# First attention of a vision tower: fetches of 48 data rows, constant key rows written once, expert weights split in four pieces

### What is the reference?

```python
h = tok(x, W)                                   # patches, rfft, projection
# attention 0: H = 8, HD = 8, T = 1024, causal
qkv = layernorm(h) @ w_qkv + b_qkv
att = einsum('bhqd,bhkd->bhqk', q, k) / sqrt(HD)
att = softmax(where(causal, att, -inf))
h = h + einsum('bhqk,bhkd->bhqd', att, v) @ w_proj + b_proj
# experts: E = 16, K = 2, F = 128
z = layernorm(h)
gate_logits = z @ gate_w + gate_b               # top 2, softmax
hid = relu(einsum('bsh,ehf->bsef', z, w1) + b1)
y = z + sum over the chosen 2 of (einsum('bsef,efh->bseh', hid, w2) + b2)
h = h + layernorm(y) * gamma + beta
# attention 1 (4 heads, not causal), slice attention
```

### What does the change do?

The stack and the fetches of attention 0 hold 48 rows (SR) instead of 51. The constant rows of the keys are no longer stored to the stack; a new step "fill" writes them once into `ks`, in six small transfers, after the second token load. The keys of both images are stored on GpSimd's queue (before, those of image 0 alone). The experts' first weights are split in four pieces at steps 0, 2, 4 and 6 of image 1, and VectorE's small tables at its step 11; before, both stood at step 13 of image 0.

```diff
--- before.py
+++ after.py
@@ -424,7 +424,8 @@
         pickq = sb("pickq", [P, heads // 2, 3, P], BF16)
         ones3 = sb("ones3", [P, 1])
         s_pick, ex_ready, ex_act, ex_dve = sem("pick"), sem("ex_ready"), sem("ex_act"), sem("ex_dve")
-    stack = nc.dram_tensor(f"{name}_stack", [NB, 2, 2, R, heads, T // 2], BF16, kind="Internal").ap()
+    SR = 6 * hd if PACK == 2 else R
+    stack = nc.dram_tensor(f"{name}_stack", [NB, 2, 2, SR, heads, T // 2], BF16, kind="Internal").ap()
 
     s_const, s_fill, s_zero = sem("const"), sem("fill"), sem("zero")
     bias_added, v_set = sem("bias_added"), sem("v_set")
@@ -449,14 +450,15 @@
 
             wait_stored(sp, b, half)
             if b == 0 and half == (1 if EXPAND else 0):
-                sp.wait_ge(s_fill, 32 * NB)
                 if PACK == 2:
                     sp.wait_ge(s_zero, 4)
+                else:
+                    sp.wait_ge(s_fill, 32 * NB)
             for a in range(PACK):
                 q_rows = stack[b, half, 0].rearrange("r (t a) x -> a r t x", a=PACK)[a]
                 k_rows = stack[b, half, 1].rearrange("r (t a) x -> a r t x", a=PACK)[a]
-                sp.dma_start(qs[b][64 * a:64 * a + R, half], q_rows).then_inc(stack_read[b][half], 16)
-                sp.dma_start(ks[b][64 * a:64 * a + R, half, 0:heads].rearrange("p (t a) x -> p t a x", a=PACK)[:, :, a],
+                sp.dma_start(qs[b][64 * a:64 * a + SR, half], q_rows).then_inc(stack_read[b][half], 16)
+                sp.dma_start(ks[b][64 * a:64 * a + SR, half, 0:heads].rearrange("p (t a) x -> p t a x", a=PACK)[:, :, a],
                              k_rows).then_inc(stack_read[b][half], 16)
 
         def send_rows(k):
@@ -476,12 +478,22 @@
                     sp.dma_start(pickq[:], io["pickq"]).then_inc(s_pick, 16)
                     sp.dma_start(ones3[:], io["ones3"]).then_inc(s_pick, 16)
 
-                for side in range(2):
+                for side in range(0 if PACK == 2 else 2):
                     for i in range(NB):
                         sp.dma_start(stack[i, :, side, 6 * hd:R].rearrange("f r h x -> f (r h) x"),
                                      io["mfill"][side].rearrange("r h (f x) -> f (r h) x", f=2)).then_inc(s_fill, 16)
+            elif what == "fill":
+
+                sp.wait_ge(s_zero, 4)
+                for i in range(NB):
+                    for half in range(2):
+                        if not expanded_here(i, half):
+                            for a in range(PACK):
+                                rows = ks[i][64 * a + SR:64 * a + R, half].rearrange("p (t a) x -> p a t x", a=PACK)
+                                sp.dma_start(rows[:, a], io["mfill"][1][:, 0:heads // PACK, 0:T // 2])\
+                                  .then_inc(s_fill, 16)
             elif what == "stack":
-                for side in range(1 if POOL_STORES and b == 0 else 2):
+                for side in range(1 if POOL_STORES else 2):
                     store(sp, b, arg, side, stack_written[arg])
             elif what == "fetch":
                 fetch(b, arg)
@@ -514,9 +526,12 @@
         if expanded_here(b, half):
             eng.wait_ge(ex_ready, heads)
             return
-        if POOL_STORES and half:
-            eng.wait_ge(keys_written[half], 48)
-        eng.wait_ge(stack_written[half], 96 * (b + 1) - (0 if not EXPAND else 48 if half else 96))
+        if POOL_STORES:
+            stored = b + 1 - (1 if expanded_here(0, half) else 0)
+            eng.wait_ge(keys_written[half], 48 * stored)
+            eng.wait_ge(stack_written[half], 48 * stored)
+        else:
+            eng.wait_ge(stack_written[half], 96 * (b + 1))
 
     def expand_plan(u):
 
@@ -535,7 +550,7 @@
         def step(what, b, arg):
             if what == "ln" and 4 in arg[1]:
                 norm.pool_ln(pool, item + b, arg[0])
-            elif what == "stack" and POOL_STORES and b == 0:
+            elif what == "stack" and POOL_STORES:
                 store(pool, b, arg, 1, keys_written[arg])
             elif what == "parts" and arg[1] == "pool":
                 split_qk(pool, b, arg[0])
@@ -640,6 +655,8 @@
                         pe.wait_ge(ex_dve, 3 * u + 3)
                         fetched.append((b, half, h0))
                 elif (b, half) not in fetched:
+                    if PACK == 2 and not any(not expanded_here(*seen[0:2]) for seen in fetched):
+                        pe.wait_ge(s_fill, 16 * PACK * 3)
                     pe.wait_ge(stack_read[b][half], 16 * 2 * PACK)
                     fetched.append((b, half))
             r = pe.matmul(out[:, 0:w], qs[b][0:K, qt // QT, hh // PACK, P * (qt % QT):P * (qt % QT) + P],
@@ -964,11 +981,11 @@
         def step(what, b, arg):
             if what == "weights":
 
-                pool.wait_ge(s_const, NCONST)
                 pool.wait_ge(s_w1, 16)
-                split3(pool, w1f[:], [w1p[0][:], w1p[1][:], w1p[2][:]], w1r[:], w1_split, 0)
-                pool.tensor_copy(w1p[2][64:128], w1p[0][64:128]).then_inc(w1_split, 1)
-                pool.wait_ge(w1_split, 6)
+                e4 = slice(4 * arg, 4 * arg + 4)
+                split3(pool, w1f[:, e4], [w1p[k][:, e4] for k in range(3)], w1r[:, e4], w1_split, 6 * arg)
+                pool.tensor_copy(w1p[2][64:128, e4], w1p[0][64:128, e4]).then_inc(w1_split, 1)
+                pool.wait_ge(w1_split, 6 * arg + 6)
             elif what == "ln" and 4 in arg[1]:
                 norm.pool_ln(pool, item + b, arg[0])
             elif what == "yln":
@@ -1069,7 +1086,7 @@
                 if s == 0:
                     pe.wait_ge(gt_kept, b + 1)
                     if b == 0:
-                        pe.wait_ge(w1_split, 6)
+                        pe.wait_ge(w1_split, 24)
                         pe.wait_ge(s_w2, 32)
                         for free in banks_free:
                             pe.wait_ge(*free)
@@ -1126,7 +1143,7 @@
                 dve.tensor_tensor(yw[:, p % 2, :], yb[:, p % 2, :], ws[:, p % 2, :], ALU.mult).then_inc(yw_done, 1)
 
         def step(what, b, arg):
-            if what == "weights":
+            if what == "tables":
                 dve.wait_ge(s_const, NCONST)
                 split3(dve, b2f[:], [b2p[:, k] for k in range(3)], b2r[:], w_split, 0)
                 split3(dve, gwf[:], [gwp[:, k] for k in range(3)], gwr[:], w_split, 5)
@@ -1661,6 +1678,7 @@
     put("tok", 0, "load")
     put("attn0", 0, "loads")
     put("tok", 1, "load")
+    put("attn0", 0, "fill")
     put("tok", 0, ("halves", 0), ("halves", 1), "join")
     for stage in range(5):
         put("attn0", 0, ("ln", (0, (stage,))), ("ln", (1, (stage,))))
@@ -1683,11 +1701,12 @@
            (9, "attn0", 1, ("qk", 0), ("parts", (0, "pool")), ("stack", 0)), (10, "attn0", 1, ("xt", 1)),
            (11, "attn0", 1, ("fetch", 0), ("qk", 1), ("parts", (1, "pool")), ("stack", 1)),
            (12, "attn0", 1, "v", "v_add", "bias"), (13, "attn0", 1, ("fetch", 1)), (6, "attn0", 0, ("sec", 0)),
-           (13, "moe", 0, "weights"), (10, "attn0", 0, ("sec", 1)), (17, "attn1", 0, "loads"),
+           (10, "attn0", 0, ("sec", 1)), (17, "attn1", 0, "loads"),
            (18, "attn0", 0, ("sec", 2))])
     spread("attn0", 1, A, closing("attn0", 0, 2, 3, 4) + opening(0,
            (5, 5, 7, 8, 9), 10, 10, 13, 14, 15, 14, 17, 18, 19, 24) + [(9, "attn0", 1, ("sec", 0)),
-           (10, "attn0", 1, ("sec", 1)), (18, "attn0", 1, ("sec", 2))])
+           (10, "attn0", 1, ("sec", 1)), (18, "attn0", 1, ("sec", 2)), (11, "moe", 0, "tables")]
+           + [(2 * c, "moe", 0, ("weights", c)) for c in range(4)])
     put("attn0", 1, "finish")
     spread("moe", 0, 32, closing("attn0", 1, 2, 3, 5) + opening(1,
            (5, 6, 7, 7, 7), 8, 9, 12, 13, 15, 15, 18, 20, 23, 26) + [(10, "attn1", 0, "consts"),
```

### What does the profiler show before the change?

The page is one execution under the profiler, slowest core; times in us unless marked ns, Lnnn a source line. Parts: engine busy times, 40 slices in busy tenths (PEclk is TensorE's granted clock), DMA queues, the critical chain, the costliest instruction groups (busy, mean ns, idle before and its releaser), DMA issues.

```text
span 577.1 us, 7881 instructions; the slowest of 8 cores (569.8 to 577.1 us)
## 1 busy us (share of the span) xinstructions
PE 478.0 (83%) x2880; PEld 196.3 (34%) x2880; DVE 369.4 (64%) x768; ACT 277.0 (48%) x547; POOL 140.5 (24%) x123
## 2 busy tenths in 40 slices
PE   8778788926999989979797796779899988858986
PEld 4232333412444333323233231232334322324443
DVE  3355699697889932439628768548877842658621
ACT  0131125732766788656454333236565698444421
POOL 8140001293000300163443212212013030173300
PEclk9886999976999999989898979778999999979999
DMA  7511220232100000000031400021330000000000
GB/s 225 189 42 63 89 81 2 56 102 71 32 2 3 2 1 1 2 1 2 0 61 52 112 0 1 1 55 57 76 92 3 0 2 1 1 0 1 2 18 19
DMA packets 18378, 21.90 MB, mean 38 GB/s; under 512 B 7165, under 2 KB 16045, under 8 KB 17700
## 3 DMA queue, kind: packets, MB, share of 16 engines
q1 hardware_dynamic: 18196, 21.01, 13.1%
q0 software_dynamic: 144, 0.39, 0.3%
HBM read 15.22 MB, written 6.32 MB: 37 GB/s over the span
## 4 chain that ended last, share of the span: by engine, by line
PE 46%; DVE 28%; ACT 7%; issue 6%; DMA 5%; SPq 4%; POOL 3%; ACTq 0%; DVEq 0%; POOLq 0%
DVE attn_mxp L793 10%; PE banks L669 8%; PE banks L645 7%; PE banks L683 6%; PE banks L1079 3%; ACT attn_probs L572 3%; PE banks L1028 3%; DMA attn_ks<-attn_stack 2%; PE banks L246 2%; PE banks L1499 2%; PE banks L1409 2%; SPq L510 2%; DMA tok_x<-tok_x_dram 2%; PE banks L1522 1%; DVE sl_mx L1603 1%
## 5 line engine op out<-in xcount | busy, mean ns | idle before, releaser
L572 ACT ACTIVATE attn_probs<-banks 128x512 f32<-128x512 f32 (+3 forms) x320 | 151.2, 537 | 106.4 <-PE banks L686 63.1
L793 DVE TENSOR_REDUCE attn_mxp<-banks 128x1 f32<-128x512 f32 (+3 forms) x320 | 177.1, 603 | 31.7 <-PE banks L645 20.6
L645 PE MATMUL banks<-attn_ks,attn_qs 99*128 99x512 bf16 (+4 forms) x320 | 109.5, 365 | 37.8 <-DVE attn_mxp L793 20.8
L683 PE MATMUL banks<-attn_qs,attn_ks 99*128 99x512 bf16 (+4 forms) x320 | 99.1, 355 | 9.9 <-ACT attn_probs L572 4.7
L669 PE MATMUL banks<-attn_probs,attn_v 128*32 128x512 f32 (+3 forms) x640 | 76.7, 552 | 1.2 <-ACT attn_ot L563 0.6
L1009 ACT ACTIVATE moe_hs<-banks,moe_b 128x512 f32<-128x512 f32 x64 | 44.0, 688 | 57.9 <-PE banks L1079 57.5
L645 PEld LDWEIGHTS banks<-attn_ks,attn_qs 128*128 128x128 bf16 (+1 forms) x320 | 31.1, 100 | 115.3 <-DVE attn_mxp L793 76.9
L962 POOL TENSOR_TENSOR moe_yt<-moe_yt,moe_yw 128x512 f32<-128x512 f32 x28 | 35.6, 1270 | 109.4 <-DVE moe_yw L1126 108.9
L1079 PE MATMUL banks<-norm_xt,moe_w1p 128*128 128x512 bf16 x192 | 56.6, 408 | 0.8 <-ACT attn_ot L563 0.8
L73 POOL TENSOR_TENSOR norm_stat<-norm_stat,norm_mhalf 128x4 f32<-128x4 f32 x16 | 16.3, 1026 | 166.0 <-DVE norm_stat L67 165.9
L683 PEld LDWEIGHTS banks<-attn_qs,attn_ks 128*128 128x128 bf16 (+1 forms) x320 | 30.3, 99 | 63.4 <-ACT attn_probs L572 45.6
(11 more groups left out here) (209 smaller groups left out, 610.3 us busy)
## 6 DMA issues: line engine op xcount, KB each, us to landing
attn_stack<-attn_parts SPq DMA_DIRECT2D x13, 192.0 KB, 2.8
tok_x<-tok_x_dram SPq DMA_DIRECT2D x2, 1152.0 KB, 9.2
tok_x<-tok_x_dram SPq DMA_DIRECT2D x2, 1024.0 KB, 11.4
attn_stack<-attn_parts SPq DMA_DIRECT2D x13, 128.0 KB, 2.8
attn_qs<-attn_stack SPq DMA_DIRECT2D x4, 396.0 KB
attn_ks<-attn_stack SPq DMA_DIRECT2D x4, 396.0 KB
attn_qs<-attn_stack SPq DMA_DIRECT2D x6, 204.0 KB
attn_ks<-attn_stack SPq DMA_DIRECT2D x6, 204.0 KB
```

The costliest lines, as they stand in the source:

```text
L572: act_e.activation(probs[:, GH * slot + j, 0:w], scores_t[:, n % SCORES, 0:w], ACT.Exp, scale=SCALE).then_inc(exp_done, 1)
L645: r = pe.matmul(out[:, 0:w], qs[b][0:K, qt // QT, hh // PACK, P * (qt % QT):P * (qt % QT) + P], ks[b][0:K, kh, hh, 0:w], start=True, stop= ...
L683: r = pe.matmul(into, ks[b][0:K, kt // 4, h0 + j, P * (kt % 4):P * (kt % 4) + P], qs[b][0:K, qh, (h0 + j) // PACK, q0 - 512 * qh:512], sta ...
L793: dve.tensor_reduce(mxp[:, k % 4, j, qt % QT, kh:kh + 1], banks[:, plan.bank[n], 0:w], AX.X, ALU.max)\
```

### How fast was the old version?

| | us |
|---|---|
| median of 2 runs | 581.95 (578.84 to 585.07) |
| profiled execution | 578.84 |
| its span on the slowest core (cores 569.8 to 577.1) | 577.1 |
| TensorE matmul busy | 478.0 (83%) |
| VectorE busy | 369.4 (64%) |
| ScalarE busy | 277.0 (48%) |
| GpSimd busy | 140.5 (24%) |
| hardware DMA queue | 13.1% of 16 engines' span |

### What was predicted before the run?

One hole of 17.1 us in TensorE near the end of image 0's attention sets the time. Gains of 15, 1.5 and 1.5 us, less 2.5 and perhaps 1, were netted as 14.5 to 16: 566 us, 8 in 10 between 559 and 574.

### Faster or slower?

Change in run time: -1.7%.

The changed kernel takes 576.9 us in the median of 14 runs (566.56 to 580.68), the kernel before, now with 12 runs, 585.08 us (576.4 to 590.85). The ratio of comparable runs is 0.9834, interval [0.9758, 0.9909]: faster by 1.7%, between 0.9% and 2.4%, some 10 us of 580.

What follows compares the result with a forecast made beforehand.

Steps and rivals of the forecast that it cites:

- Two waits, one behind the other: Near the end of image 0's attention: TensorE's 17.1 us hole has two causes, 10.66 us for image 1's keys, 5.25 for VectorE.
- Few DMA engines for 51 rows: Image 1's key fetch: 51 rows spread over about 3 of 16 engines at 72 GB/s; 48 rows should use all.
- VectorE held by GpSimd: VectorE's small table splits beside GpSimd's weight splits: some 16 us of waiting for GpSimd; apart from them, none expected.
- The hole shrinks to about 2 us, 15 gained, and 1.5 more from the clock: End of image 0's attention: hole from 17.1 to about 2 us, 15 gained, plus 1.5 from matmuls after it.
- The clock term: Matmuls after the hole: the clock granted in it fell to 0.50 and held them back; 1.5 us more gained.
- The second fetch, feared late by 1 us: Image 1's second fetch: may be late by 1 us, counted against the gain.
- At the start 1.5: Kernel start: SyncE saves 4.20 us of fill before the second token load, for which TensorE waits 3.00; 1.5 us gained.
- Tables now cost about 2.5 us in a busy stretch: VectorE's table splits at place 11 of image 1: about 2.5 us lost, counted against the gain.
- The fear that the few engines were due to the layout: Rival: fetch stays 12 us and split weights hold VectorE for 16 us in image 1; 583 us; within 2%, chance 0.25.
- The four places given to the pieces of the weights: GpSimd's weight splits at places 0, 2, 4 and 6 of image 1: four quarters of about 4 us should hide.

### Why was the prediction right in kind and wrong in size?

**Main cause of the measured outcome.** The gain comes from one hole of 17.5 us in image 0's attention, a stretch in which TensorE waited first for image 1's keys and then for VectorE. The change closes it to 3.6 us, and about a third of the 13.9 us won is given back 70 us later: cores 0 to 5 of the profiled run all lose 5.0 to 6.2 us where VectorE's table splits, now at step 11 of image 1, stand ahead of the operations that make the maxima rows, for which TensorE then waits. With only these tables moved one step later the kernel took 564.1 us, 0.9709 of the kernel before instead of 0.9834.

**Two waits, one behind the other: right, and shown.** With 51 rows fetched again and all else as changed, TensorE waited 12.2 us for the keys and the ratio was 0.9994. With 48 rows and the splits back in image 0, it waited 12.8 us for VectorE, ratio 0.9912. Only both together close the hole.

**Few DMA engines for 51 rows: right.** The 51-row fetch runs at a DMA share of 0.20 and 72 to 74 GB/s whether VectorE is busy or not, and TensorE had its keys 14.3 us after the first issue (115.98 to 130.32 us); with 48 rows it ran at a share of 0.95, and it was 6.8 us (113.81 to 120.60 us). The Trainium skill, page DMA: Bandwidth & Descriptors, section "Why a DMA increments its semaphore by 16 and not by 1", says that a transfer runs on the largest number of engines up to 16 that divides its slowest dimensions; an estimate by that rule is 3 engines for 51 rows, a share of 0.19, and all 16 for 48. The trace agrees, with 0.20 and 0.95.

**VectorE held by GpSimd: right.** Table splits of 128x128 took as long as GpSimd's 128x2048 ones beside them (4.16 and 4.05 us), and 0.22 to 0.29 us when placed behind the maxima rows of image 1, where GpSimd was idle. Reductions from PSUM kept their time: one of 512 columns took 0.68 us in the mean beside GpSimd's splits and 0.68 us without them. The page SBUF — State Buffer of the Trainium skill, section "Who interferes with whom", calls the pair of ports that the two engines share an exclusive lock that is held for the instruction, and takes VectorE instructions with at most one input in SBUF, outside its two-port modes, from it. In these numbers the trace agrees with both.

**"The hole shrinks to about 2 us, 15 gained, and 1.5 more from the clock": the 15 right, the 1.5 wrong.** From the last score to the end of the last wait it was 17.14 us before and 2.24 us after, 14.9 gained. Some luck is in this: the keys landed 6.7 us after the first issue and not 5.5, but that issue now stood 4.6 us ahead of the last score's end and not 3.7. The clock term failed: the products behind the wait still ran at half clock (eight took 1.94 us, 1.93 us before, 1.06 at full clock), since the clock fell for 3.4 us even behind this short wait. And the few matmuls that used to run between the two waits now stand behind the one, about 1 us. So the stretch from the last score to the next product with the values shrank by 13.9 us and not by 16.5, and by about 200 us cores 0 to 5 had won 12.2 to 14.8 us on what they were ahead just before the hole. The second fetch, feared late by 1 us, was never waited for.

**"At the start 1.5": about right.** Cores 0 to 5 were 0.3 to 4.4 us ahead before the hole, core 1 by 1.3; with the constant rows sent through the stack again, the eight cores were 1.0 us behind in the mean. The wait for the second token load went from 3.00 to 0.98 us, but the clock was lower there, so that 16 matmuls took 6.67 instead of 4.98 us.

**"Tables now cost about 2.5 us in a busy stretch": the step that failed.** This term held no more than the wait. The wait of 2.40 us came, though no row was given for the 2.5; what was missing is what a wait does to TensorE's clock. It fell from 1.00 to 0.50, from the level of 2.4 GHz to that of 1.2, on core 1 from 1.4 us after the wait and for 6.8 us. The whole cost 5.0 us on core 1, 2.6 more than the wait. This is shown from both sides: with the wait removed, in two kernels (tables one step later, and tables and weights back in image 0), no core had a fall there, nor had one in the kernel before; with the wait kept (51 rows fetched again, and the weights split in one piece), all eight cores had it, even with a hole of 12 us some 70 us earlier. A theory that the clock fell because TensorE no longer rested in the hole is thereby out.

**The sum.** Forecast net 14.5 to 16 us, though its terms give 14.5, or 15.5 without the late fetch, and the 566 us takes the 16. On core 1 it was 13.9 us of hole and 1.3 of start, less 5.0, together 10.2, and 10.4 us measured at 215 us; the ratio says 9.7 of 582 us. From the 581.95 us known beforehand the ratio leads to 572.3 us, near the upper end of the range of 559 to 574. The median of 576.9 us lies above it: three of the 14 runs took 566.6 to 567.6 us and eleven 575.0 to 580.7, a spread for which the sum has no term and whose cause stays open. That those three lie near 566 us does not bear the sum out, for its terms missed by 5 us. The fear that the few engines were due to the layout did not come true. The four places given to the pieces of the weights were read wrongly, too: nothing in them holds GpSimd back, and it split from 119.3 to 139.9 us, where it had split before (118.5 to 135.0 us). That image 1's keys are now stored on GpSimd's queue was not tested alone.

### What carries over to other kernels?

Where two waits end one behind the other, price each with the other removed, and look at how many DMA engines a transfer uses before moving it: 48 instead of 51 rows halved the time to the keys. When work is moved off a stall, read what the same engine does right behind its new place: the tables behind the maxima rows cost nothing here, one step earlier 5 us. And price a wait of TensorE with the half-clock stretch that follows it: 2.4 us of waiting cost 5.0. Nor did the shorter wait give the clock back: the same eight products took 1.94 us behind it and 1.93 us behind the whole hole.

### What did the runs show of the hardware that was not expected?

- A wait of 2.40 us in otherwise busy TensorE work was followed by a stretch at 0.50 of the clock on every core of the three kernels that had it, and wait and stretch together cost 3.7 to 4.0 us where the stretch was 3.4 us long (7 of these 24 cores), 5.0 to 5.2 us where it was 6.8 us (14) and 6.2 us where it was 10.2 us (3). The stretch began between 0.8 us before the end of the wait and 2.4 us after it. The wait of 2.24 us at 118 us on core 1 was followed by 3.4 us at 0.50.
- A GpSimd step placed later in the program did not start later: the list orders each engine's work and delays none of it. GpSimd began to split the weights at 118.5 us before, and at 119.3 us with the splits placed in image 1.
- Of VectorE's casts and subtractions next to GpSimd, not each is held: in the kernel with the splits back in image 0, a subtraction of 128x16 at 124.66 us took 0.18 us and the cast behind it 3.91 us. The subtraction had started 0.02 us ahead of GpSimd's next operation, of 4.08 us, and the cast 0.20 us behind that start. But a subtraction of 128x128 that started 0.77 us ahead of a GpSimd cast, at 115.84 us, still took 2.83 us, so what decides which of them waits stays open.
